# Attention's row maxima: a two-operand scan in place of a reduction and a tree of comparisons

### Which function is being tuned?

```python
scores = jnp.einsum('bhsr,bhlr->bhsl', q_r, k_r)    # 16 heads, 256 queries, 1601 keys
attn = jax.nn.softmax(scores, axis=-1)
ctx_c = jnp.einsum('bhsl,bld->bhsd', attn, kv_rope)
```

### What was edited?

Both chunks of a pair now belong to one query block. ScalarE still copies the bank 6 chunk to SBUF. VectorE then runs one `tensor_tensor_scan` over the bank 7 chunk and that copy: from column to column it carries the larger of the running value and the two operands, and writes the running value over the copy, as bfloat16. The last column is the pair's maximum. The reduction of 404 columns, the tree and one of the two last reductions are gone; what remains is one reduction over two last columns for each query block. The chunk beside tile 5 moves to tile 4.

```diff
-MAX_AT = [0, 1, 2, 5, 6, 7, 8, 9]
-TREE_AT = 10
+MAX_AT = [0, 1, 2, 4, 6, 7, 8, 9]
+NEGM_AT = 10
+LOWEST = -3.0e38
...
                 def chunk(it, c, first=False, at=6):          # ScalarE
                     act.wait_ge(mxb_ready[l], it * MN + c + 1)
-                    half = len(MCH) // 2
                     if c == 0 and not first:
-                        act.wait_ge(mx_tree[l], 3 * it - 2)
-                    if c == half and not first:
-                        act.wait_ge(max_ready[l], 2 * it)
-                    nc.scalar.activation(mxb[:, c // len(MCH), (c + half) % len(MCH), :], psum[:, at, 0:MW],
-                                         ACT.Copy).then_inc(mxb_set[l], 1)
+                        act.wait_ge(max_ready[l], it)
+                    nc.scalar.activation(mxb[:, c, :], psum[:, at, 0:MW], ACT.Copy).then_inc(mxb_set[l], 1)
...
-                        j = JQ // 2 * own + c // len(MCH)      # TensorE
-                        pe.matmul(psum[:, at, 0:MW], q1[:, ds(it * QB + j * P, P)],
-                                  k1[:, ds(it // 8 * LK + MCH[c % len(MCH)], MW)],
+                        pe.matmul(psum[:, at, 0:MW], q1[:, ds(it * QB + c // 2 * P, P)],
+                                  k1[:, ds(it // 8 * LK + MCH[2 * (c % 2) + own], MW)],
                                   start=True, stop=True).then_inc(ready[l], 1)
...
                 def chunk(it, c, first=False, at=7):          # VectorE
                     dve.wait_ge(mx_ready[l], it * MN + c + 1)
-                    if c == 0 and not first:
-                        dve.wait_ge(max_ready[l], 2 * it)
-                    nc.vector.tensor_reduce(mxp[:, c:c + 1], psum[:, at, 0:MW], AX.X,
-                                            ALU.max).then_inc(mx_read[l], 1)
-                copied = mxb.rearrange("p j m k -> p j (m k)")
-                def compare(it, n):
...
-                    width = len(MCH) * MW // 2 ** (n + 1)
-                    nc.vector.tensor_tensor(copied[:, :, 0:width], copied[:, :, 0:width], copied[:, :, width:2 * width],
-                                            ALU.max).then_inc(mx_tree[l], 1)
+                    dve.wait_ge(mxb_set[l], it * MN + c + 1)
+                    nc.vector.tensor_tensor_scan(mxb[:, c, :], psum[:, at, 0:MW], mxb[:, c, :], LOWEST,
+                                                 ALU.max, ALU.max).then_inc(mx_read[l], 1)
+                last_of = mxb.rearrange("p (j m) k -> p j m k", j=JQ)[:, :, :, MW - 1]
...
-                    nc.vector.tensor_reduce(negm[:, half:JQ], mxp[:, :].rearrange("p (j m) -> p j m", j=half), AX.X,
-                                            ALU.max, negate=True).then_inc(max_ready[l], 1)
-                    dve.wait_ge(mx_tree[l], 3 * it + 3)
-                    nc.vector.tensor_reduce(negm[:, 0:half], copied[:, :, 0:len(MCH) * MW // 8], AX.X, ALU.max,
-                                            negate=True).then_inc(max_ready[l], 1)
+                    nc.vector.tensor_reduce(negm[:, :], last_of, AX.X, ALU.max, negate=True).then_inc(max_ready[l], 1)
...
                         if t in MAX_AT and more:
                             chunk(it + AHEAD, MAX_AT.index(t))
-                        if t == TREE_AT and more:
-                            compare(it + AHEAD, 0)
-                        if t == TREE_AT + 1 and more:
+                        if t == NEGM_AT and more:
                             maxima(it + AHEAD)
```

More of the change, by code:

```diff
@@ L90, in build @@
         wsc = sb("wsc", [P, 4, 4])
-        mxp = sb("mxp", [P, MN])
         negm = sb("negm", [P, JQ], BF16)
@@ L133, in build @@
         exp_low = r_w[:, 4736:4736 + 5 * QB // 2].bitcast(BF16).rearrange("p (n q) -> p n q", n=5)
-        mxb = r_w[:, 6016:6016 + MN * MW // 2].bitcast(BF16).rearrange("p (j m k) -> p j m k", j=JQ // 2, m=len(MCH))
+        mxb = r_w[:, 6016:6016 + MN * MW // 2].bitcast(BF16).rearrange("p (c k) -> p c k", c=MN)
         acc_sb = r_w[:, 7632:7632 + JQ * VW].rearrange("p (a j d) -> p a j d", a=2, j=2)
@@ L220, in build @@
         st_ready, exp_done, pv_done = both("st_ready"), both("exp_done"), both("pv_done")
-        mx_ready, mx_read, max_ready, row_ready, row_set, acc_read, low_dve, low_pool, out_set, part_sum, mxb_ready, mxb_set, mx_tree = (both(n) for n in (
+        mx_ready, mx_read, max_ready, row_ready, row_set, acc_read, low_dve, low_pool, out_set, part_sum, mxb_ready, mxb_set = (both(n) for n in (
             "mx_ready", "mx_read", "max_ready", "row_ready", "row_set", "acc_read", "low_dve", "low_pool", "out_set", "part_sum",
-            "mxb_ready", "mxb_set", "mx_tree"))
+            "mxb_ready", "mxb_set"))
         ct_turned, ct_out, ct_low, o_mm, o_added = (both(n) for n in ("ct_turned", "ct_out", "ct_low", "o_mm", "o_added"))
@@ L833, in max_chunks @@
                             pe.wait_ge(row_set[l], row)
-                        j = JQ // 2 * own + c // len(MCH)
-                        pe.matmul(psum[:, at, 0:MW], q1[:, ds(it * QB + j * P, P)],
-                                  k1[:, ds(it // 8 * LK + MCH[c % len(MCH)], MW)],
+                        pe.matmul(psum[:, at, 0:MW], q1[:, ds(it * QB + c // 2 * P, P)],
+                                  k1[:, ds(it // 8 * LK + MCH[2 * (c % 2) + own], MW)],
                                   start=True, stop=True).then_inc(ready[l], 1)
                 def max_row(it, taken):
-                    pe.wait_ge(max_ready[l], 2 * it + 2)
+                    pe.wait_ge(max_ready[l], it + 1)
                     if taken is not None:
@@ L1145, in chunk @@
                     dve.wait_ge(mx_ready[l], it * MN + c + 1)
-                    if c == 0 and not first:
-                        dve.wait_ge(max_ready[l], 2 * it)
-                    nc.vector.tensor_reduce(mxp[:, c:c + 1], psum[:, at, 0:MW], AX.X,
-                                            ALU.max).then_inc(mx_read[l], 1)
-                copied = mxb.rearrange("p j m k -> p j (m k)")
-                def compare(it, n):
[L1155 to L1158, removed]
-                    width = len(MCH) * MW // 2 ** (n + 1)
-                    nc.vector.tensor_tensor(copied[:, :, 0:width], copied[:, :, 0:width], copied[:, :, width:2 * width],
-                                            ALU.max).then_inc(mx_tree[l], 1)
+                    dve.wait_ge(mxb_set[l], it * MN + c + 1)
+                    nc.vector.tensor_tensor_scan(mxb[:, c, :], psum[:, at, 0:MW], mxb[:, c, :], LOWEST,
+                                                 ALU.max, ALU.max).then_inc(mx_read[l], 1)
+                last_of = mxb.rearrange("p (j m) k -> p j m k", j=JQ)[:, :, :, MW - 1]
                 def maxima(it, first=False):
-                    for n in (1, 2):
-                        compare(it, n)
                     dve.wait_ge(mx_read[l], it * MN + MN)
@@ L1168, in maxima @@
                         dve.wait_ge(row_ready[l], it)
-                    half = JQ // 2
-                    nc.vector.tensor_reduce(negm[:, half:JQ], mxp[:, :].rearrange("p (j m) -> p j m", j=half), AX.X,
-                                            ALU.max, negate=True).then_inc(max_ready[l], 1)
-                    dve.wait_ge(mx_tree[l], 3 * it + 3)
-                    nc.vector.tensor_reduce(negm[:, 0:half], copied[:, :, 0:len(MCH) * MW // 8], AX.X, ALU.max,
-                                            negate=True).then_inc(max_ready[l], 1)
+                    nc.vector.tensor_reduce(negm[:, :], last_of, AX.X, ALU.max, negate=True).then_inc(max_ready[l], 1)
                 def low(it, n):
@@ L1215, in attention @@
                         chunk(n, c, first=n == 0, at=first_banks(n, c)[1])
-                    compare(n, 0)
                     maxima(n, first=n == 0)
```

### What does the profiler show before the change?

The page is one execution under the profiler, slowest core; times in us unless marked ns, Lnnn a source line. Parts: engine busy times, 40 slices in busy tenths (PEclk is TensorE's granted clock), DMA queues, the critical chain, the costliest instruction groups (busy, mean ns, idle before and its releaser), DMA issues.

```text
span 1710.9 us, 39119 instructions
## 1 busy us (share of the span) xinstructions
PE 1476.8 (86%) x12303; PEld 885.5 (52%) x12514; DVE 1280.0 (75%) x2070; ACT 1004.4 (59%) x1869; POOL 824.2 (48%) x700
## 2 busy tenths in 40 slices
PE   6887888888888888876999888888888888878998
PEld 6533555555555555735454354555555555564554
DVE  6387777777777777689999777777777777776555
ACT  2455767676767676464455676767676767652111
POOL 5002555656565657000899355565556655660000
PEclk9998999999999999988999799999999999997999
DMA  8100000000000000400000100000000000030000
GB/s 256 56 19 1 1 0 0 0 0 0 0 0 0 0 0 1 173 0 2 9 1 1 52 1 0 0 0 0 0 0 0 0 0 0 1 110 1 1 13 13
DMA packets 5846, 30.38 MB, mean 18 GB/s; under 512 B 841, under 2 KB 2889, under 8 KB 3625
## 3 DMA queue, kind: packets, MB, share of 16 engines
q1 hardware_dynamic: 5796, 29.70, 5.0%
HBM read 28.65 MB, written 1.05 MB: 17 GB/s over the span
## 4 chain that ended last, share of the span: by engine, by line
PE 51%; DVE 20%; issue 14%; POOL 10%; ACT 4%; DMA 1%; DVEq 0%; SPq 0%; ACTq 0%; POOLq 0%
PE psum L835 10%; PE psum L875 7%; PE psum L859 7%; PE psum L858 6%; DVE r_w L1160 5%; PE psum L877 4%; POOL r_w L381 3%; POOL r_w L372 3%; DVE mxp L1148 2%; DVE negm L1173 2%; PE psum L1018 2%; PE psum L1019 2%; POOL r_w L385 2%; POOL r_ctx L381 2%; PE psum L1017 1%
## 5 line engine op out<-in xcount | busy, mean ns | idle before, releaser
L372 POOL TENSOR_TENSOR r_w<-pr 128x512 bf16<-128x512 f32 x512 | 569.9, 1116 | 484.0 <-ACT pr L516 481.2
L516 ACT ACTIVATE pr<-psum 128x512 f32<-128x512 f32 x768 | 456.4, 598 | 306.0 <-PE psum L859 271.6
L1148 DVE TENSOR_REDUCE mxp<-psum 128x1 f32<-128x404 f32 x512 | 293.6, 576 | 171.8 <-PE psum L835 163.8
L835 PE MATMUL psum<-k,r_q 128*128 (+1 forms) x1024 | 295.4, 361 | 124.6 <-DVE mxp L1148 114.3
L877 PE MATMUL psum<-v,r_w 128*128 (+2 forms) x3328 | 389.8, 198 | 0.0
L875 PE MATMUL psum<-v,pr 128*128 (+1 forms) x3072 | 373.9, 224 | 7.4 <-DVE r_w L1180 6.4
L859 PE MATMUL psum<-r_q,k 65*128 (+2 forms) x832 | 329.0, 395 | 12.0 <-DVE mxp L1148 2.0
L875 PEld LDWEIGHTS psum<-v,pr 128*128 128x128 bf16 x3072 | 285.6, 99 | 99.2 <-issue 23.1
L877 PEld LDWEIGHTS psum<-v,r_w 128*128 128x128 bf16 (+1 forms) x3328 | 310.3, 101 | 48.8 <-issue 8.0
L835 PEld LDWEIGHTS psum<-k,r_q 128*128 (+1 forms) x1024 | 96.3, 101 | 336.4 <-DVE mxp L1148 134.4
L504 ACT ACTIVATE r_w<-psum 128x404 bf16<-128x404 f32 x512 | 256.0, 503 | 10.2 <-PE psum L835 5.6
(11 more groups left out here) (247 smaller groups left out, 2155.8 us busy)
## 6 DMA issues: line engine op xcount, KB each, us to landing
r_q<-in_wq SPq DMA_DIRECT2D x2, 2048.0 KB, 21.6
r_q<-in_kcq SPq DMA_DIRECT2D x2, 1536.0 KB, 21.1
r_w<-in_ff SPq DMA_DIRECT2D x3, 1024.0 KB, 6.9
r_q<-in_down SPq DMA_DIRECT2D x2, 1088.0 KB, 10.9
r_w<-in_gate SPq DMA_DIRECT2D x2, 1056.0 KB, 6.3
r_q<-in_up SPq DMA_DIRECT2D x2, 1056.0 KB, 6.2
r_ctx<-in_wo SPq DMA_DIRECT2D x1, 2048.0 KB, 32.2
r_q<-in_wo SPq DMA_DIRECT2D x1, 2048.0 KB, 12.8
```

Source lines behind the costliest of these rows:

```text
L372: nc.gpsimd.tensor_tensor(exp_low[0:rows, slot, :], exp_f[slot][0:rows], exp_high[slot][0:rows], ALU.subtract).then_inc(low_pool[l], 1)
L516: nc.scalar.activation(exp_f[SLOT_OF[t]][0:ROWS[t]], psum[0:ROWS[t], BANK_OF[t], :], ACT.Exp).then_inc(exp_done[l], 1)
L835: pe.matmul(psum[:, at, 0:MW], q1[:, ds(it * QB + j * P, P)], k1[:, ds(it // 8 * LK + MCH[c % len(MCH)], MW)], start=True, stop=True).then ...
L1148: nc.vector.tensor_reduce(mxp[:, c:c + 1], psum[:, at, 0:MW], AX.X, ALU.max).then_inc(mx_read[l], 1)
```

### What were the times without the change?

| before | |
|---|---|
| median of 3 executions | 1724.74 us (1717.83 to 1727.93) |
| the profiled execution: span | 1710.9 us |
| its busy shares | PE 86%, DVE 75%, ACT 59%, POOL 48% |
| chain that ended last | PE 51%, DVE 20%, issue 14%, POOL 10%, ACT 4% |
| scores: L858, L859 | 403 and 395 ns a product |
| values: L875, L877 | 224 and 198 ns a product, 8 a tile |
| products for the maxima: L835 | x1024, 361 ns each |
| tree of comparisons: L1160 | x192, 250.3 us busy |
| stretch of 400 to 600 us (in the first attention) | PE busy 173.72, DVE 153.11, ACT 139.28, POOL 119.65 us; granted PE clock 0.95 |

### What was expected?

TensorE was taken to bound the attention steps, losing time in waits for VectorE. 3.1 us won less 2.5 us lost, 0.6 us a step or about 37 us over 64 steps, gave 1688 us, range 1640 to 1740.

### Did it help?

New time over old: 1.0702, so slower.

The changed kernel took 1839.93 us (median of 4 executions, 1835.66 to 1844.41), the kernel before beside it 1722.18 us. The ratio is 1.0702, with a 95% interval of 1.0659 to 1.0745: slower by 118 us.

A forecast was written before the change was run, and what follows sets the result against it.

The forecast's parts named there:

- The bound: Attention steps: TensorE is the limit and loses time waiting for VectorE, about 2.05 us a step at the first chunk reduction.
- The gain: Head of each attention step: without the tree and its last reductions, about 3.1 us a step come back.
- The scan's length: VectorE's scan at each pair: about 0.96 us by estimate, lower bound 0.58 us, against the reduction's 576 ns.
- The loss at close pairs: Tight runs of tiles: 1.65 us a tile instead of 1.22; with outputs near tile 4, some 2.5 us a step lost.
- The slower case: Scan over 1.1 us and TensorE's new idles keeping the clock low: 0.5 us more a step, about 1755 us; chance 0.24.

### Why was the prediction wrong?

The prediction was 1688 us, 1640 to 1740 us, from 3.1 us a step won by the missing tree less 2.5 us a step lost at close pairs, over 64 attention steps. A pair is the two products for the maxima beside one tile; close pairs stand beside neighbouring tiles. It was measured at 1839.93 us against 1722.18 us.

**Main cause.** Each scan now stands behind ScalarE's exponential and copy, and TensorE, in the order of its program, waits at the next pair for the scan. With the scan left in place but its second operand taken from data that nobody has to wait for, the kernel took 1659.67 us: the wait is worth 180.3 us, more than the whole loss of 118 us. Put alone into the kernel before, with its short reduction and its tree, the same wait cost 89.6 us. The scan's rate is the second, smaller part: a plain comparison of the same operands (577 ns) behind the same waits took 1715.41 us, so the 0.42 us more cost 124.5 us with the wait. Without it they cost 89.6 us: 1659.67 us less the 1570.12 us, in a single execution, of the reduction alone, with no scan, no tree and no wait for the copy. The equal 89.6 us of the two are chance. With either one alone taken out, the changed kernel was no slower than before, so the loss of 118 us needs both.

**The bound.** That TensorE loses time to waits for VectorE was right. From 400 to 600 us it stayed the busiest engine, and its idle time was 2.2 us a step before and 3.7 us after.

**The gain.** It was put at 3.1 us a step: a wait of 2.05 us, 0.8 us for the clock, 0.3 us for the row of maxima. The clock did rise, from 0.95 to 1.00 in that stretch, 1.00 being the level of 2.4 GHz. With the reduction alone the kernel took 2.3 us a step less than before, in a single execution (1570.12 against 1719.87 us). So this term was too high by 0.8 us. The wait was put rightly: from tile 0 to tile 1 the second products of the pairs lay 3.45 us apart before and 1.34 us in that run. Some 0.3 us of the 0.8 us are, by estimate, the price of the move to tile 4: from tile 2 to tile 6 they lay 4.89 us apart before and 5.19 us in that run.

**The scan's length.** It was put at 0.96 us and measured 0.996 us: right. A plain comparison of the same shape took 577 ns, so the scan took 419 ns more, 1.04 ns a column if it is spread over the 404 columns. The Trainium skill, "DVE: opcode table, instruction layouts, handler registers and perf-mode slots", section "Datapath and trigger behaviour", says that the built-in scan runs at half throughput. The trace comes near it: 996 ns are 1.73 times 577 ns, for whole instructions; no run here had another width to part what a column costs from what an instruction costs.

**The loss at close pairs: the step that failed.** The prediction saw the order product, exponential, copy, scan, next product, and priced it at 2.5 us a step: 1.65 us instead of 1.22 us from one close pair to the next, five times a step, and a little for the outputs near tile 4. Measured, the scan and its wait cost 4.2 us a step ((1839.93 - 1570.12) / 64). The time from the second product of a pair to that of the next shows where (us, means in the stretch of 400 to 600 us; the last column of the second row is from 1200 to 1400 us):

| from tile to tile | 0-1 | 1-2 | 2-4 | 4-6 | 6-7 | 7-8 | 8-9 | 9-0 |
|---|---|---|---|---|---|---|---|---|
| the changed kernel | 2.26 | 1.44 | 3.22 | 3.12 | 1.96 | 1.44 | 1.90 | 3.52 |
| the reduction alone, no wait for the copy | 1.34 | 1.18 | 2.74 | 2.45 | 1.26 | 1.21 | 1.18 | 3.48 |

The differences add up to 4.0 us a step. The term was mis-sized in three places:
- The five intervals from one close pair to the next cost 2.8 us, against 2.15 us by the prediction's own figures. Its 1.65 us held inside a run, where 1.44 and 1.90 us take turns. From tile 0 to tile 1 it was 2.26 us: the first scan of a run pays for exponential, copy and scan in full, with nothing yet running beside it.
- It left out the row of maxima, whose product goes into bank 7 as well and waits for the third scan of the step: 8.0 us in 10.75 steps. From tile 2 to tile 4 the time grew by 0.5 us.
- It put tile 4 down to the outputs. From tile 4 to tile 6 the time grew by 0.7 us, and the timeline shows another delay: the copy stands behind an exponential whose buffer TensorE frees only after the pair. With the pair back at tile 5 the kernel took 1794.22 us, 0.7 us a step less.

4.2 us lost less 2.3 us won is 1.9 us a step, 120 us over 64 steps, the measured loss. This closes by construction, as both are counted from the same run.

**The slower case.** The prediction named one, at 1755 us, with the wrong conditions: a scan over 1.1 us and a clock that stays low. The scan was shorter and the clock high, and the kernel was slower than that all the same.

### What carries over to other kernels?

When one instruction takes in the results of two engines, it waits for both: write down what must now happen between a buffer's filling and its release, engine by engine, and price that whole order for the first item of a run as well as for the middle. Longer work that stands in the way once a step can cost less than shorter work that stands between two instructions of the busiest engine many times a step: the tree cost 149.8 us here, the scan and its wait 269.8 us, though VectorE was busy for 50 us less. And before a slot of a schedule is moved, see who frees the buffers there: a slot that looks emptier may stand in front of the very work that it waits for.

### What did the runs show of the hardware?

The costs of the wait for the copy and of the longer instruction are not a plain sum: 145.3 and 89.6 us apart, 269.8 us together, 35 us more than their sum, all counted from the single execution at 1570.12 us. A short instruction may hide partly beside TensorE's other work, and a longer one behind a wait may not; no run tested this. VectorE's subtraction of 128x512 elements, untouched by any of this, took 679 ns on average before, 793 ns after, 889 ns with the plain comparison in the scan's place and 680 ns with the changed kernel's pair back at tile 5, in the stretch of 400 to 600 us; what it met there was not tested.
